# An audio tower on eight cores: keys and queries of four heads projected as even and odd columns, the rotary mixing product replaced by sums and differences

## The chip, the cores and the metric

One Trainium2 chip, all eight cores. The batch of 16 is divided: each core computes two items from start to end on its own, with its own copy of all weights, and no core talks to another. The time is device microseconds of the slowest core. A profile is one execution; its rows are those of the slowest core (core 2 before).

## The reference, cut to what matters

A convolution front end turns x (16, 64, 2048) into h (16, 128, 1024): 128 tokens per item, width 1024. Then

```python
h = h + attention(layernorm(h))     # 16 heads of 64, causal, rotary on all 64 columns
h = h + ffn(layernorm(h))           # router: top 16 of 64 experts of rank 8

def _rotate_every_two(x):           # swaps neighbours, without a sign
    r = jnp.stack((x[..., 1::2], x[..., ::2]), axis=-1)
    return r.reshape(x.shape)
q, k = (x * cos + _rotate_every_two(x) * sin for x in (q, k))
logits = jnp.einsum('bhqd,bhkd->bhqk', q, k)
out = softmax(causal(logits) / 8) @ v @ Wo
```

For the even and odd columns e and o of a head, the sum of the rotated pair is (e + o)(cos + sin) and the difference is (e - o)(cos - sin). A score is half the sum of the products of the sums plus half those of the differences; the factor 0.5 is in the scale of the softmax.

## The kernel before, in words

Every fp32 operand of a large product is split in an fp16 high and an fp16 low part, scaled by a power of two, and three products are made: high with high, high with low, low with high (`steps_of`). ScalarE (ACT) makes the high part of a weight piece of 128x2048 (L441), VectorE (DVE) the low part in two halves (L1278, `weight_half(step, half)`), and ScalarE also squares each piece (L463), from which TensorE (PE, `total`) and VectorE (`kq_scale`, `one_scale`) make the scale. Pieces come through a ring of eight buffers, loaded by SyncE.

The order on each engine is written out by hand: each engine has one queue, and semaphores tie them. The stages of one core: convolution and norms; the layer norm and V projection; attention; output projection (`project_out(f, first, last)`: item and half f, pairs of heads first to last); second layer norm; router and experts (`score_experts`, `expand`, `contract`).

Attention before runs over eight pairs of heads j. `project_qk(j)` makes Q and K of two heads, 128 rows (2 heads x 64 columns) by 256 tokens each, in 48 matmuls of 256 columns. VectorE copies the result (`e_part`, L1367), TensorE multiplies it with a 128x128 fp32 matrix that gives sums and differences (`mix`, L859), VectorE multiplies by the table (`rotate`, L1374) and splits in high and low (`qk_part`, L1383 and L1149). `score(j)` then makes two mask matmuls (L870) and twelve of 64 rows x 128 columns (L713), the two heads in the two halves of the array's rows. Then `maxima(j)` on VectorE (L1389, L1392), `exps(j)` on ScalarE (L551), `invert(j)` on VectorE, `divide(j)` on GpSimd (L429), `transpose_p(j)` on TensorE (L887), `pt_part(j)` on ScalarE and VectorE, `weigh_v(j)` on TensorE (L713), `o_part(j)` on ScalarE and VectorE. TensorE's loop puts `mix(j)` and `score(j)` amid the projection of pair j+1, and VectorE's loop is

```python
for j in range(PAIRS - 1):
    maxima(j); e_part(j + 1); weight_half(3 + j, 1); invert(j)
    pt_part(j - 1); o_part(j - 2); rotate(j + 1); qk_part(j + 1)
    weight_half(4 + j, 0)
    ...
```

After attention VectorE runs `residual` (L1414), `token_moments`, `layer_norm` (L1246), the low parts of the expert weights, `xt_part` (L1149), `choose`, `gate_z`; TensorE runs the rest of `project_out`, `transpose_xn` (L786), `score_experts`, `expand`, `contract_high`, `contract_low`.

## Time and profile before

| | |
|---|---|
| median of 2 runs | 193.99 us (193.96 to 194.02) |
| the profiled execution: its time | 194.77 us |
| its span on core 2 (first to last instruction) | 193.0 us |
| spans of the other cores | 190.0 to 192.8 us |
| PE busy | 182.6 us (95%) |
| DVE busy | 156.1 us (81%) |
| ACT busy | 131.3 us (68%) |
| POOL busy | 15.4 us (8%) |
| mean granted TensorE clock, core 2 | 0.982 (1.000 on most cores) |

Busy shares are averages over all stages. The profiled execution's time is 1.8 us above its span, and 0.8 us above the median.

### The profile page before, as it was taken

How to read it: one execution, taken by the hardware profiler on the slowest of the kernel's cores; microseconds unless marked ns; L12 is line 12 of the kernel's file. 1: busy time of each engine (PE TensorE's matmuls, PEld its weight loads, DVE VectorE, ACT ScalarE, POOL GpSimd, SP SyncE). 2: the span in 40 equal slices, each digit the busy share in tenths (PEclk: the TensorE clock that was granted, in tenths of full speed). 3: DMA queues.
4: the chain of work that ended last, by engine and by line, in shares of the span. 5: the costliest groups of instructions: out<-in, count | busy, mean ns of one | idle time of the engine just before them, and what ended most of it. 6: DMA issues, size and time to landing. Idle time of an engine off the chain costs nothing.

```text
span 193.0 us, 3281 instructions; the slowest of 8 cores (190.0 to 193.0 us)
## 1 busy us (share of the span) xinstructions
PE 182.6 (95%) x1243; PEld 119.7 (62%) x1243; DVE 156.1 (81%) x327; ACT 131.3 (68%) x193; POOL 15.4 (8%) x30
## 2 busy tenths in 40 slices
PE   7799999999999999999999999999898999779994
PEld 2588887777544458768767787785443455344452
DVE  1989796688789998999898888788975799797642
ACT  4899495987979977978959868795585860281100
POOL 1000101031310000002202202021020100100000
PEclk9999999999999999999999999999999999998888
DMA  4999993000999699356234164300000000000022
GB/s 78 179 283 346 338 321 126 0 2 0 233 284 328 229 251 319 127 192 217 76 149 163 54 221 104 119 0 0 0 0 3 0 0 5 0 0 0 3 109 109
DMA packets 4831, 23.97 MB, mean 124 GB/s; under 512 B 768, under 2 KB 1408, under 8 KB 2256
## 3 DMA queue, kind: packets, MB, share of 16 engines
q1 hardware_dynamic: 4656, 23.54, 39.5%
q10 hardware_dynamic: 160, 0.23, 0.5%
q8 instruction: 10, 0.16, 0.4%
q14 instruction: 5, 0.04, 0.1%
HBM read 22.72 MB, written 1.05 MB: 123 GB/s over the span
## 4 chain that ended last, share of the span: by engine, by line
PE 57%; DVE 21%; issue 10%; ACT 8%; DMA 2%; ACTq 0%; POOLq 0%; POOL 0%; DVEq 0%
PE banks L707 23%; PE banks L733 6%; ACT prob L551 4%; PE banks L743 4%; PE banks L805 4%; PE banks L821 4%; PE banks L812 4%; DVE kq L1278 2%; DVE vo_lo L1278 2%; DMA xn<-token_w 2%; DVE mx L1389 2%; DVE qk L1374 2%; PE banks L1108 2%; PE banks L1118 2%; PE banks L1109 2%
## 5 line engine op out<-in xcount | busy, mean ns | idle before, releaser
L707 PE MATMUL banks<-xt_hi,kq 128*128 128x256 f16 x256 | 45.4, 273 | 0.0
L463 ACT ACTIVATE square_out<-raw 128x2048 bf16<-128x2048 f32 x20 | 38.2, 1909 | 0.3
L707 PE MATMUL banks<-xt_lo,kq 128*128 128x256 f16 x128 | 34.9, 273 | 0.0
L1278 DVE SCALAR_TENSOR_TENSOR kq<-raw,scl,kq 128x1024 f16<-128x1024 f32 (+1 forms) x20 | 29.7, 1492 | 0.5 <-ACT kq L441 0.2
L707 PEld LDWEIGHTS banks<-xt_hi,kq 128*128 128x128 f16 x256 | 25.2, 98 | 5.7 <-issue 1.7
L441 ACT ACTIVATE kq<-raw,scl 128x2048 f16<-128x2048 f32 x12 | 23.8, 2001 | 3.9 <-DVEq L1314 2.6
L1278 DVE SCALAR_TENSOR_TENSOR vo_lo<-raw,scl,vo_hi 128x1024 f16<-128x1024 f32 (+1 forms) x14 | 19.8, 1430 | 0.0
L551 ACT ACTIVATE prob<-banks,nb,unscale 128x128 f32<-128x128 f32 x32 | 14.2, 454 | 8.1 <-DVE nb L1392 8.1
L441 ACT ACTIVATE vo_hi<-raw,scl 128x2048 f16<-128x2048 f32 x8 | 15.8, 2005 | 2.0 <-DVEq L1331 2.0
L733 PE MATMUL banks<-split,cwh_dup 128*128 128x512 f32 (+1 forms) x63 | 14.8, 376 | 1.1 <-DVE split L1149 1.1
L707 PEld LDWEIGHTS banks<-xt_lo,kq 128*128 128x128 f16 x128 | 12.5, 98 | 3.5 <-issue 2.3
L429 POOL TENSOR_TENSOR pn<-prob,rinv 128x512 f32<-128x512 f32 x8 | 8.3, 1039 | 78.9 <-DVE rinv L1399 78.9
L707 PE MATMUL banks<-vo_hi,o_hi 128*128 128x512 f16 x32 | 12.2, 380 | 1.5 <-DVE vo_lo L1278 0.8
L733 PEld LDWEIGHTS banks<-split,cwh_dup 128*128 128x128 f32 x63 | 10.9, 189 | 3.5 <-DVE split L1149 1.4
L707 PE MATMUL banks<-vo_hi,o_lo 128*128 128x512 f16 x32 | 12.1, 379 | 0.0
L707 PE MATMUL banks<-vo_lo,o_hi 128*128 128x512 f16 x32 | 12.1, 379 | 0.0
L421 POOL TENSOR_TENSOR rstd<-var,half_neg 128x1 f32<-128x1 f32 x8 | 6.3, 784 | 70.1 <-DVE var L1176 43.2
L441 ACT ACTIVATE xt_hi<-banks 128x512 f16<-128x512 f32 x8 | 4.3, 594 | 10.7 <-PE banks L786 10.7
L441 ACT ACTIVATE pair<-xs 64x512 fp32r<-64x512 f32 (+7 forms) x14 | 9.5, 689 | 0.8 <-DMA xs<-x 0.5
L707 PE MATMUL banks<-kq,xt_hi 128*128 128x512 f16 x32 | 9.7, 387 | 0.0
L859 PE MATMUL banks<-e,cst 128*128 128x512 f32 x16 | 8.5, 616 | 0.6 <-DVE e L1367 0.5
L743 PE MATMUL banks<-pair,cwl_pair 128*128 128x512 f32 x32 | 8.6, 397 | 0.0
(175 smaller groups left out, 361.7 us busy)
## 6 DMA issues: line engine op xcount, KB each, us to landing
raw<-w_all SPq DMA_DIRECT2D x20, 1024.0 KB, 8.5
out<-raw SPq DMA_DIRECT2D x3, 256.0 KB, 2.1
cst<-const SPq DMA_DIRECT2D x1, 320.0 KB, 7.4
xs<-x SPq DMA_DIRECT2D x1, 259.2 KB, 6.6
xs<-x SPq DMA_DIRECT2D x2, 128.0 KB, 5.1
out<-raw SPq DMA_DIRECT2D x2, 128.0 KB, 1.9
xs<-x SPq DMA_DIRECT2D x1, 252.8 KB, 7.5
xn<-token_w ACTq DMA_DIRECT2D x1, 128.0 KB, 3.5
```

Source lines behind the costliest of these rows:

```text
L429: pool.tensor_tensor(out=pn[:, :, :], in0=prob[:, :, :], in1=rinv[:, :].unsqueeze(2).to_broadcast([P, NH, P]), op=ALU.mult).then_inc(divid ...
L441: return act.activation(dst, src, ACT.Copy, **kw)
L463: act.activation(square_out[:, :], raw[piece % RING][:, :], ACT.Square, accum_out=sq[:, sq_col(piece):sq_col(piece) + 1]).then_inc(squared, 1)
L551: act.activation(prob[:, c, :], s_ps[:, hh, b * P:(b + 1) * P], ACT.Exp, bias=nb[:, c:c + 1], scale=u_exp[j // 2], accum_out=rsum[:, c:c + ...
L707: last = pe.matmul(o, l, r, start=first, stop=end)
L733: pe.matmul(dst, cwh_dup[:, k * H:(k + 1) * H], split[b][:, c0 + k:c1 + k], start=(k == 0 and c0 % BLK == 0), stop=False)
L743: last = pe.matmul(conv_ps[b][blk], cwl_pair[:, m * H:(m + 1) * H], pair[b][:, t0 + 2 * m:t0 + 2 * m + BLK], start=False, stop=(m == 3))
L805: pe.matmul(v_ps[b, f], xt_hi[:, k, tokens], vo_hi[:, c:c + BLK], start=k == 0, stop=False)
L812: pe.matmul(v_ps[b, f], xt_lo[:, k, tokens], vo_hi[:, c:c + BLK], start=False, stop=False)
L821: last = pe.matmul(v_ps[b, f], xt_hi[:, k, tokens], vo_lo[:, c:c + BLK], start=False, stop=k == KC - 1)
L859: pe.matmul(mix_ps, mix32, e32[:, :], start=True, stop=True).then_inc(mixed, 1)
L1278: return dve.scalar_tensor_tensor(out=dst, in0=src, scalar=scl[:, scale_col:scale_col + 1], in1=hi, op0=ALU.mult, op1=ALU.subtract)
```

## The change: what it does

Attention now runs over four groups of four heads (n). The columns of the key and query weights are laid out anew on the host: of each 256 columns (four heads) the 128 even ones first, then the 128 odd ones. `project_qk(n, which)` makes K (0) or Q (1) of four heads: 24 matmuls of 256 columns for the even columns in bank 0, 24 for the odd ones in bank 1. ScalarE copies the even half (`e_part`), VectorE adds and subtracts the odd half from PSUM (two operations of 256 columns), multiplies both by their tables in one operation of 512, and splits them. The mixing product and its matrix are gone. `score(n)` makes four mask matmuls and 48 matmuls of 32 rows x 128 columns for four heads, in four banks. `qk_hi` and `qk_lo` are single; `prob`, `mx`, `nb`, `rsum` and `rinv` are double. The order of the weight halves, squares and totals is written anew on all engines, and small accumulators change banks. Further on, the low parts of the first expert weights are made in halves and moved ahead of the layer norms they used to follow, `one_scale` of the last weights comes after `xt_part`, `square(19)` ahead of `xt_part`, and `project_out` is cut elsewhere.

```diff
@@ ScalarE
-                    act.wait_ge(qk_made, 2 * (n - 1))
+                    act.wait_ge(qk_made, 2 * (n - 2) + which + 1)
...
+            def e_part(n, which):
+                i = 2 * n + which
+                act.wait_ge(e_made, i + 1)
+                if i > 0:
+                    act.wait_ge(summed, i)
+                copy(even[:, :], qk_ps[0][:, which * GT:(which + 1) * GT]).then_inc(e_copied, 1)
...
             kq_weight(1, 0)
+            e_part(0, 0)
             square(9)
+            kq_weight(1, 1)
+            e_part(0, 1)
             square(10)
-            kq_weight(1, 1)
+            kq_weight(2, 0)
             square(11)
+            kq_weight(2, 1); e_part(1, 0); exps(0); exps(1); pt_part(0); e_part(1, 1)
+            square(12); o_part(0); pt_part(1); kq_weight(3, 0)
+            square(13); square(14); e_part(2, 0); o_part(1); exps(2); exps(3); pt_part(2)
+            e_part(2, 1); kq_weight(3, 1); o_part(2); pt_part(3); square(15)
+            square(16); o_weight(0); e_part(3, 0); o_part(3); exps(4); exps(5); pt_part(4)
+            e_part(3, 1); o_weight(1); o_part(4); pt_part(5); o_weight(2)
+            o_weight(3); o_part(5); exps(6); exps(7); pt_part(6); square(17); o_part(6)
...
@@ TensorE
+            def project_qk(n, which, between={}):
+                i = 2 * n + which
+                pe.wait_ge(kq_low, i + 1)
+                for odd in range(2):
+                    if i > 0:
+                        pe.wait_ge((e_copied, summed)[odd], i)
+                    dst = qk_ps[odd][:, which * GT:(which + 1) * GT]
+                    for k in range(KC):
+                        if (odd, k) in between:
+                            between[odd, k]()
+                        c = k * KQ_COLS + odd * P
+                        last = products(dst, [...], start=k == 0, stop=k == KC - 1)
+                    last.then_inc((e_made, qk_made)[odd], 1)
-            def mix(j):
-                pe.matmul(mix_ps, mix32, e32[:, :], start=True, stop=True).then_inc(mixed, 1)
             def score(n):
+                pe.wait_ge(qk_low, 2 * n + 2)
+                for h in range(4):
+                    pe.matmul(s_ps[:, h, 0:GT], ident_bf[:, :], mask..., start=True, stop=False)
                 for b in range(B):
+                    for h in range(4):
+                        r = slice(h * HC, (h + 1) * HC)
+                        pairs = [(parts(qk_hi, qk_lo, r, sd, 1, t), parts(qk_hi, qk_lo, r, sd, 0, t))
+                                 for sd in range(2)]
+                        sums_of.append((s_ps[:, h, t], pairs, False, b == B - 1))
+                    last = together(sums_of)
...
+            for n in range(1, QUADS):
+                j = 2 * n - 2
+                inside = {(1, 1): partial(score, n - 1)}
+                if n == 2:
+                    inside[1, 0] = partial(weigh_v, 1)
+                if n == 3:
+                    inside[0, 6] = lambda: total(o_total, O_PIECES, o_totalled, (o_low, 3))
+                    inside[1, 4] = partial(weigh_v, 3)
+                project_qk(n, 0, inside)
+                inside = {(1, 0): partial(transpose_p, j), (1, 4): amid_odd}   # weigh_v(j), transpose_p(j + 1)
+                project_qk(n, 1, inside)
+            project_out(0, 0, 2); project_out(1, 0, 2); weigh_v(5); score(QUADS - 1)
+            project_out(0, 2, 4); project_out(1, 2, 4); project_out(2, 0, 2); transpose_p(6)
+            project_out(2, 2, 4); weigh_v(6); transpose_p(7)
+            project_out(0, 4, 6); project_out(1, 4, 6); weigh_v(7); total(a_total, ...)
+            project_out(0, 6, 7); project_out(1, 6, 7); project_out(0, 7, 8); project_out(1, 7, 8)
+            project_out(2, 4, PAIRS)
...
@@ VectorE
+            def qk_part(n, which):
+                i = 2 * n + which
+                dve.wait_ge(qk_made, i + 1)
+                dve.wait_ge(e_copied, i + 1)
+                dve.tensor_tensor(out=sums[:, 0, :], in0=even[:, :], in1=odd, op=ALU.add)
+                dve.tensor_tensor(out=sums[:, 1, :], in0=even[:, :], in1=odd, op=ALU.subtract).then_inc(summed, 1)
+                dve.tensor_tensor(out=both, in0=both, in1=rot..., op=ALU.mult).then_inc(rotated, 1)
+                dve.tensor_copy(qk_hi[:, :, which, :], sums[:, :, :]).then_inc(qk_high, 1)
+                subtract(qk_lo[:, :, which, :], sums[:, :, :], qk_hi[:, :, which, :]).then_inc(qk_low, 1)
...
             kq_weight(1, 0)
+            qk_part(0, 0); kq_scale(2); weight_half(3, 0); weight_half(3, 1)
+            qk_part(0, 1); weight_half(4, 0); maxima(0); maxima(1); weight_half(4, 1); invert(0)
+            qk_part(1, 0); kq_scale(3); invert(1); pt_part(0); weight_half(5, 0); o_part(0)
+            weight_half(5, 1); pt_part(1)
+            qk_part(1, 1); weight_half(6, 0); maxima(2); maxima(3); o_part(1); weight_half(6, 1); invert(2)
+            qk_part(2, 0); invert(3); pt_part(2); weight_half(7, 0); o_part(2); pt_part(3)
+            qk_part(2, 1); weight_half(7, 1); one_scale(O_, ...); maxima(4); maxima(5); weight_half(8, 0)
+            o_part(3); invert(4); qk_part(3, 0); invert(5); weight_half(8, 1); pt_part(4); o_part(4); pt_part(5)
+            qk_part(3, 1); weight_half(9, 0); weight_half(9, 1); o_part(5); maxima(6); maxima(7)
+            weight_half(10, 0); invert(6); weight_half(10, 1); invert(7); pt_part(6); ...
             token_moments(B)
+            a_half(0, 0)
             layer_norm(B)
-            ab_weight(a_hi, a_lo, A_PIECES, A_, aw_high, aw_low, 0)
+            a_half(0, 1)
...
             residual(1, 0)
-            ab_weight(a_hi, a_lo, A_PIECES, A_, aw_high, aw_low, 1)
+            a_half(1, 0)
             residual(1, 1)
             token_moments(B + 1)
+            a_half(1, 1)
...
             choose(0)
-            one_scale(B_, b_total, b_totalled, b_scaled, A_, u_ab, SCALING)
             xt_part(B + 1, 0)
             xt_part(B + 1, 1)
+            one_scale(B_, b_total, b_totalled, b_scaled, A_, u_ab, SCALING)
```

## Rows read from the trace of the kernel before

**Rows 1.** Stretch of 20 us amid attention: busy time of each engine, granted clock, DMA share.

```profile
100.00:120.00 20.00, 19.75 (x191) 15.32 (x189) 17.86 (x31) 17.33 (x38) 3.12 (x3) 1.00 0.38 122
```

**Rows 2.** Timeline of TensorE, one pair of heads: start, duration, line, operation, count, idle before.

```profile
113.60 0.38 PE L870 MATMUL banks<-mask_bf,ident_bf 128*128 128x256 bf16 x2
...
113.91 0.23 PE L713 MATMUL banks<-qk_hi 64*128 64x128 f16 x2
...
114.20 0.22 PE L713 MATMUL banks<-qk_hi,qk_lo 64*128 64x128 f16 x2
...
114.36 0.28 PE L707 MATMUL banks<-xt_hi,kq 128*128 128x256 f16 x1
114.47 0.27 PE L707 MATMUL banks<-xt_lo,kq 128*128 128x256 f16 x1
...
115.02 0.60 PE L887 MATMUL banks<-cst,pn 128*128 128x128 f32 x4
...
116.01 0.39 PE L929 MATMUL banks<-sq,cst 128*128 128x4 f32 x2
...
116.90 1.02 PE L859 MATMUL banks<-e,cst 128*128 128x512 f32 x2
117.76 0.27 PE L707 MATMUL banks<-xt_hi,kq 128*128 128x256 f16 x1
```

**Rows 3.** Timeline of VectorE, one pair of heads.

```profile
106.60 0.69 DVE L1389 TENSOR_REDUCE mx<-banks 128x4 f32<-128x512 f32 x1
...
107.46 0.68 DVE L1367 COPY e<-banks 128x512 f32<-128x512 f32 x1
...
110.58 0.41 DVE L1149 TENSOR_TENSOR o_lo<-banks,o_hi 128x256 f16<-128x256 f32 x1
110.92 0.68 DVE L1374 TENSOR_TENSOR qk<-banks,cst 128x512 f32<-128x512 f32 x1
...
112.70 1.28 DVE L1278 SCALAR_TENSOR_TENSOR kq<-raw,scl,kq 128x1024 f16<-128x1024 f32 x1
```

**Rows 4.** Timeline of ScalarE, the same pair.

```profile
107.59 0.46 ACT L551 ACTIVATE prob<-banks,nb,unscale 128x128 f32<-128x128 f32 x1 [0.96 <-DVE nb L1392]
...
109.34 0.60 ACT L441 ACTIVATE pt_hi<-banks 128x512 f16<-128x512 f32 x1
109.82 0.40 ACT L441 ACTIVATE o_hi<-banks 128x256 f16<-128x256 f32 x1
110.08 2.03 ACT L441 ACTIVATE kq<-raw,scl 128x2048 f16<-128x2048 f32 x1
111.98 1.93 ACT L463 ACTIVATE square_out<-raw 128x2048 bf16<-128x2048 f32 x1
```

**Rows 5.** Timeline of TensorE where attention begins.

```profile
71.12 0.28 PE L707 MATMUL banks<-xt_hi,kq 128*128 128x256 f16 x1
```

**Rows 6.** Timeline of VectorE, the operation ahead of its first attention work.

```profile
75.70 0.75 DVE L1278 SCALAR_TENSOR_TENSOR gr_lo<-g,scl,gr_hi 128x512 f16<-128x512 f32 x1
```

**Rows 7.** Timeline of ScalarE, the operation behind the high part of key piece 1.

```profile
75.74 1.89 ACT L463 ACTIVATE square_out<-raw 128x2048 bf16<-128x2048 f32 x1
```

**Rows 8.** Timeline of TensorE: first router score, and what follows 24 of them.

```profile
160.25 0.19 PE L707 MATMUL banks<-gr_hi,xt_hi 128*128 128x64 f16 x1
...
160.94 0.59 PE L707 MATMUL banks<-kq,xt_hi 128*128 128x512 f16 x2
```

**Rows 9.** Timeline of VectorE after attention.

```profile
149.71 0.75 DVE L1414 SCALAR_TENSOR_TENSOR h_res<-banks,unscale,h_res 128x512 f32<-128x512 f32 x1 [1.21 <-PE banks L707]
...
154.02 1.00 DVE L1246 TENSOR_SCALAR xn<-h_res,ln_mv,rstd 128x512 f32<-128x512 f32 x2 [0.66 <-POOL rstd L421]
...
167.42 0.16 DVE L1268 TENSOR_REDUCE sqt<-banks 128x1 f32<-128x2 f32 x1
...
168.86 1.29 DVE L1149 TENSOR_TENSOR xt_lo<-banks,xt_hi 128x512 f16<-128x512 f32 x2
```

**Rows 10.** Timeline of TensorE: the second item's router scores.

```profile
170.20 0.20 PE L707 MATMUL banks<-gr_hi,xt_hi 128*128 128x64 f16 x1 [1.58 <-DVE xt_lo L1149]
```

More of the change, by code:

```diff
@@ L102, in audio_tower_kernel @@
     cst = sb("cst", [P, 5 * P], F32)
-    ident, rot, ones, mask32, mix32 = (cst[:, i * P:(i + 1) * P] for i in range(5))
+    ident, ones, mask32 = (cst[:, i * P:(i + 1) * P] for i in (0, 3, 4))
+    rot = cst[:, P:3 * P].rearrange("p (sd t) -> p sd t", sd=2)
     mask_bf = sb("mask_bf", [P, P], BF16)
@@ L662, in _ @@
             square(18)
+            square(19)
             def gate_exps(b):
@@ L708, in products, with together @@
                 return last
-            def both_heads(sums):
+            def together(sums):
                 for two in zip(*(steps_of(*s) for s in sums)):
@@ L865, in score @@
+            def score(n):
+                pe.wait_ge(qk_low, 2 * n + 2)
+                if n > 0:
+                    pe.wait_ge(exp_made, n * 2 * NH)
                 else:
@@ L900, in weigh_v @@
                         sums.append((o_ps[hh * HD:(hh + 1) * HD, b * P:(b + 1) * P], [(v, p)], True, True))
-                    last = both_heads(sums)
+                    last = together(sums)
                 last.then_inc(o_made, 1)
@@ new lines, in _ @@
+            project_out(0, 0, 2)
+            project_out(1, 0, 2)
+            weigh_v(5)
+            score(QUADS - 1)
+            project_out(0, 2, 4)
+            project_out(1, 2, 4)
+            project_out(2, 0, 2)
+            transpose_p(6)
+            project_out(2, 2, 4)
+            weigh_v(6)
+            transpose_p(7)
+            project_out(0, 4, 6)
+            project_out(1, 4, 6)
+            weigh_v(7)
+            total(a_total, A_PIECES, a_totalled, (exp_made, PAIRS * NH))
@@ L1521, in _ @@
             router_weight()
[L1522 removed]
             kq_weight(1, 0)
[L1524 to L1525 removed]
+            qk_part(0, 0)
+            kq_scale(2)
             weight_half(3, 0)
[L1527 to L1551 removed]
@@ L1552, in _ @@
-            maxima(PAIRS - 1)
+            weight_half(3, 1)
+            qk_part(0, 1)
+            weight_half(4, 0)
+            maxima(0)
+            maxima(1)
+            weight_half(4, 1)
+            invert(0)
+            qk_part(1, 0)
+            kq_scale(3)
+            invert(1)
+            pt_part(0)
+            weight_half(5, 0)
+            o_part(0)
+            weight_half(5, 1)
+            pt_part(1)
+            qk_part(1, 1)
+            weight_half(6, 0)
+            maxima(2)
@@ new lines, in _ @@
+            maxima(3)
+            o_part(1)
+            weight_half(6, 1)
+            invert(2)
+            qk_part(2, 0)
+            invert(3)
+            pt_part(2)
+            weight_half(7, 0)
+            o_part(2)
+            pt_part(3)
+            qk_part(2, 1)
+            weight_half(7, 1)
+            one_scale(O_, o_total, o_totalled, o_scaled, V_, u_vo, 1.0)
+            maxima(4)
+            maxima(5)
+            weight_half(8, 0)
+            o_part(3)
+            invert(4)
@@ L1553, in _ @@
+            qk_part(3, 0)
+            invert(5)
+            weight_half(8, 1)
+            pt_part(4)
+            o_part(4)
+            pt_part(5)
+            qk_part(3, 1)
+            weight_half(9, 0)
+            weight_half(9, 1)
+            o_part(5)
+            maxima(6)
+            maxima(7)
+            weight_half(10, 0)
+            invert(6)
             weight_half(10, 1)
-            pt_part(PAIRS - 2)
-            o_part(PAIRS - 3)
+            invert(7)
+            pt_part(6)
@@ L1556, in _ @@
             weight_half(11, 0)
-            invert(PAIRS - 1)
-            o_part(PAIRS - 2)
+            o_part(6)
             weight_half(11, 1)
-            pt_part(PAIRS - 1)
+            pt_part(7)
             one_scale(A_, a_total, a_totalled, a_scaled, None, None, None)
-            o_part(PAIRS - 1)
+            o_part(7)
             residual(0, 0)
```

323 lines of the change are left out of this document (127 added, 196 removed).

## The prediction

> **What bounds the kernel now.** I read the busy shares first (PE 95%), then a stretch amid attention, then the timelines of the engines over one pair of heads. Between 100 and 120 us PE is busy for 19.75 of 20 us, DVE for 17.86, ACT for 17.33 [rows 1]. So PE is the bound there, with two engines close behind. One pair on PE takes 7.9 us: 48 projection matmuls at 0.109 (5.25), the score 0.76 (113.60 to 114.36), transposes and weighing of v 0.99 (115.02 to 116.01), mixing 0.86 (116.90 to 117.76) [rows 2]. DVE's pair holds some 6.7 us of work, summed from the prices below. After attention the bound changes: from the first residual at 149.71 DVE runs on almost without a gap until PE's router scores for the second item at 170.20, which waited 1.58 us for it [rows 9, 10]. Behind that PE leads again.
>
> **The prices.** Steps are from start to start; on DVE and ACT a next start lies about 0.08 ahead of an end (low part of o: 0.41 long, next start after 0.34 [rows 3]), so where one row alone stands I take its duration less 0.08. A matmul of 512 columns is taken at twice the 0.109 of one of 256 (114.36 to 114.47 [rows 2]).
> - PE: mixing goes, 8 x 0.86 = 6.9 us of the bounding engine.Projection stays at 384 matmuls.
> - The score of four heads, S: before, two pairs cost 2 x 0.76 = 1.52, each time 0.31 for two masks and 0.45 for six groups of two; groups follow at 0.058 (five steps in 0.29) [rows 2]. Now four masks take 0.53 and there are 12 groups of four. If four matmuls in different row strips share 0.058 as two do, S = 0.53 + 12 x 0.058 + 0.1 for the change back = 1.3. If small matmuls come no closer than one per 0.029 (24 of 64 columns in 0.69 [rows 8], and 0.058 for two above), S = 0.53 + 48 x 0.029 + 0.1 = 2.0. If four strips don't overlap at all, S = 0.53 + 48 x 0.058 + 0.1 = 3.4. Both rows can also be the columns streaming, so they don't decide between 1.3 and 2.0; I take the middle, 1.65, and keep the ends.
> - DVE per unit (n, which), Q: sum and difference of 256 columns with PSUM, priced as the low part of o, 0.34 each; 0.1 for the wait on them; multiply, cast and subtract stay at 1.78 (110.92 to 112.70). Q = 2.6 until the low part is there, against 0.60 + 1.78 before: 0.2 more per unit. The multiply now reads SBUF, not PSUM; no row has that form, so I bound its change by nothing and by the half of a 512-column step: -0.3 to +0.3 a unit, and take 0.
> - Unchanged: maxima of two pairs 2 x 0.86; a weight half 1.2; o 0.34; pt 0.6, as the copy of as many columns; one scale 1.44 (167.42 to 168.86), inverting 0.15 as its first small step [rows 3, 9]. On ACT: four exps 1.75, pt 0.48, o 0.26, a high part 1.90, a square 2.0; the new copy of 256 columns as o, 0.3 (at most 0.4) [rows 4].
> - Layout, tables, banks and DMAs: same sizes and counts, nothing. Double `prob` and `rinv`: `exps` no longer wait for `divide`; no row shows such a wait as last, so nothing.
>
> On the score the skill has a rule for either end. "Start-to-start never drops below ≈25 ns however small N is" (the Trainium skill, TensorE: Matmul & The Clock Gate, section on the gap of 56 ns): by it S would be 0.53 + 48 x 0.025 + 0.1 = 1.8, an estimate. The same page's part on packing small matmuls has tiles in different row strips start about 4 ns apart, which is the end at 1.3. The rows show two of them starting within 0.02 us of each other, which is with the second rule, but no four.
>
> **The new queues, by hand.** Two of the new waits couple the engines. The odd half of a projection unit waits for the sums of the unit before (`summed`), and everything of PE queues behind it. And `score(n)` waits for the low parts of both units, while DVE can do only one weight half before it waits for `scores`.
>
> First score. PE starts unit 0 at 71.12 [rows 5], ends it at 76.5, and ends unit 1 at 82.2, 0.4 of it a wait for the total behind `square(9)`, now behind the high part ending 75.74 [rows 7] and a copy. DVE is free at 76.4 [rows 6]: two weight halves to 78.8, Q to 81.4, scale to 82.8, two halves to 85.25, Q: the low part of unit 1 is there at 87.95. PE has ended its even half of unit 2 at 84.8, waits until 86.0 for the sums, and until 87.95 for the score: 2.8 us lost on the engine that bounded before.
>
> Score 0 to 1: S, then DVE alone: maxima 1.72, half 1.2, invert 0.15, Q 2.6, scale 1.4, invert 0.15, pt 0.6, half 1.2, o 0.34, half 1.2, pt 0.6, Q 2.6 = 13.8, with 0.1 of latency 13.9. 15.5 in all.
> Score 1 to 2: S, then PE's odd rest 2.3, even half 2.6, transposes 0.53 (0.60 long); ACT pt 0.5, copy 0.3, high part 1.9 (it stands behind both); DVE half 1.2, o 0.34, pt 0.6, Q 2.6, latencies 0.3 = 13.2. 14.85.
> Score 2 to 3: S; DVE's maxima begin 0.4 late behind one more half and a scale, end 2.1 after the score; it waits 0.3 for the first output weight (ACT); half, o: 1.5; 0.8 for the exps, which stand behind that weight and a copy; invert, Q, invert, half, pt: 4.7; then PE weighs and transposes 1.0, four k of projection 1.3, two `project_out` blocks 2.6, weighs 0.5: 14.85. 16.5.
> So a score comes each 15.6 us, as two pairs did before (15.7). The freed 1.7 us of PE a round becomes waiting.
>
> Score 3 starts at 87.95 + 15.5 + 14.85 + 16.5 = 134.8. From there PE: S, nine `project_out` blocks (6 x 1.3 + 3 x 0.65 = 9.75), two transposes and weighings 2.0, a total 0.15, and 1.6 of waits (exps, the half ahead of `pt_part(7)`, `one_scale` ahead of `o_part(7)`): first residual at 150.1, against 149.71: +0.4.
>
> After it. DVE took 20.5 us to PE's step at 170.20. Two waits of 0.66 for GpSimd's root [rows 9] are now filled by weight halves (-1.3), four halves in place of two wholes +0.25, `one_scale` leaves the path -1.44 (it then stands ahead of `gate_z`, hidden under PE's 0.7 of router scores and twelve matmuls of 512 columns, 2.6). `square(19)`, 2.0, now stands ahead of ACT's `xt_part`: ACT is through at 158.3 where the transposes are there at 157.9, +0.4. That is -2.1. Beyond, PE's work is the same.
>
> Sum: +0.4 - 2.1 = -1.7. The profiled execution would go from 194.77 to 193.1; from the median, 193.99 - 1.7 = **192.3 us**. If the covers fail: the root waits return with 1.3, the scale with 1.44. With S at 1.3, 4 x 0.35 less: 190.9; at 2.0: 193.7. That is its own range.
>
> **Rivals.**
> 1. PE stays the bound. If DVE and ACT have more slack than my queues say, a round costs PE's own sum: 96 x 0.109 + S + 2 x 0.99 = 14.1, not 15.6: three rounds save 4.6, and the time is 187.7. For it: busy 17.86 of 20 on DVE leaves 2.1. Against: the round through DVE is a chain with PE in it, so slack doesn't add up. Its sign would be PE without a wait ahead of the scores 1 to 3.
> 2. Slower: four 32-row matmuls don't run together in `score`. S = 3.4 instead of 1.65, four times, 7.0 us: 199.3. It decides (2%) from S = 3.05. For it: no row shows a 32-row matmul or a strip that starts at row 96. Against: two 64-row ones overlap completely.
> 3. The queues hold worse than I laid them: each of ACT's new copies behind a 2 us square or high part costs half of one (1 us) in half of the eight units, +4: 196.3. For it: `e_part(3, 0)` stands behind `square(16)` and an output weight. Against: in my schedule it is just in time.
>
> **How the numbers follow.** This kernel's measurement tells a change from none at about 2%, 3.9 us: faster is under 190.1, slower above 197.9. Forecast 192.3: 0.47. Rival 1, and half-way to it: 0.28, nearly all of it faster. Rival 2: 0.08. Rival 3: 0.17, most of it within 2%. With S at its low end a little of the forecast gets near the line. Faster 0.30, same 0.60, slower 0.10. The range reaches half-way into rival 1 and to rival 3: 188.7 to 196.3.
>
> **What the profile after would show.** Right: PE idle for 2 to 3 us before the first score near 85 to 88; scores about 15.6 apart; sums of 0.41 each; S near 1.65; DVE's first `layer_norm` without a root wait; the first residual near 150, the router scores of item 2 near 168.5. Wrong if PE runs through attention without waits, if S is near 3.4, or if ACT is what the sums wait for. Of the clock: core 2's mean was 0.982 of full where most cores had 1.000, and its span lies 2 to 3 us above theirs; the prediction leaves that as it is, and a core that keeps or loses the clock would move the time by about as much.

## The result, and the profile after

The changed kernel takes 196.72 us (median of 17 runs, 195.71 at the least), the kernel before 194.28 on the same chip (16 runs). The ratio is 1.0119, 95% interval 1.0089 to 1.0148: slower by 1.2%, some 2.3 us, still within 2% of no change. The forecast was 1.7 us faster, and the range ended at 196.3. Executions in which a whole die ran at a lower clock and took several per cent longer are left out of all ratios.

The page of the changed kernel, profiled at 196.59 us: span, busy shares, and the chain that ended last by engine.

```profile
span 194.8 us, 3458 instructions; the slowest of 8 cores (193.5 to 194.8 us)
PE 174.8 (90%) x1323; PEld 116.6 (60%) x1323; DVE 158.1 (81%) x339; ACT 134.1 (69%) x201; POOL 19.2 (10%) x30
PE 44%; DVE 35%; issue 9%; ACT 5%; DMA 3%; POOL 2%; POOLq 1%; ACTq 0%; DVEq 0%
```

PE's share of the chain fell from 57% to 44%, DVE's rose from 21% to 35%. PE was relieved as planned, and waits for DVE took its place.

The head ends at 70.7 to 73.3 us, differently from core to core and run to run in both kernels. So stages are compared from PE's first projection matmul of attention on, "t = 0" below. On cores at full clock:

| us behind t = 0 | before | after | predicted |
|---|---|---|---|
| scores 0, 1, 2, 3 | | 17.0, 32.9, 47.4, 64.5 | 16.8, 32.3, 47.2, 63.7 |
| first residual | 78.6 | 81.3 | 79.0 |
| router scores, item 2 | 99.1 | 100.1 | 97.4 |
| last matmul | 116.1 | 118.3 | 114.4 |

The whole of attention in one row each (stretch, its length, busy time of PE, PE's loads, DVE, ACT, POOL, granted clock, DMA share, GB/s), core 0, from t = 0 to the first residual, before and then after:

```profile
72.00:150.60 78.60, 76.48 (x703) 55.36 (x703) 68.19 (x142) 60.47 (x112) 8.31 (x8) 1.00 0.32 110
```

```profile
72.36:153.63 81.27, 71.19 (x789) 53.13 (x789) 69.83 (x150) 62.93 (x120) 10.23 (x8) 1.00 0.35 108
```

PE's busy time fell by 5.3 us, its idle time rose from 2.1 to 10.1. VectorE is not full either: from score 2 to the first residual it idles 7.4 of 33.8 us (core 0), 4.5 of it for results of ScalarE. So what takes the time there is a chain through several engines, and not VectorE's work alone.

PE in the changed kernel, slowest core, around its first and its second score; this answers [rows 2]:

```profile
87.59 0.28 PE L742 MATMUL banks<-xt_hi,kq 128*128 128x256 f16 x1 [0.94 <-DVE sums L1407]
...
89.50 1.00 PE L890 MATMUL banks<-mask_bf,ident_bf 128*128 128x256 bf16 x4 [1.41 <-DVE qk_lo L1171]
...
106.36 0.61 PE L890 MATMUL banks<-mask_bf,ident_bf 128*128 128x256 bf16 x4 [0.30 <-DVE qk_lo L1171]
106.90 0.23 PE L748 MATMUL banks<-qk_hi 32*128 32x128 f16 x4
106.96 0.22 PE L748 MATMUL banks<-qk_lo,qk_hi 32*128 32x128 f16 x4
...
107.68 0.28 PE L742 MATMUL banks<-xt_hi,kq 128*128 128x256 f16 x1
```

The first score stands behind two waits, 2.35 together. There four masks take 1.00, where at 106.36 they take 0.61: the clock has fallen. A score of four heads takes 1.32 (106.36 to 107.68), and four 32-row matmuls share 0.06.

Two more waits of PE on the same core, between score 3 and the first residual, and VectorE's longest there:

```profile
140.25 0.38 PE L742 MATMUL banks<-vo_hi,o_hi 128*128 128x512 f16 x1 [0.87 <-DVE vo_lo L1300]
145.55 0.66 PE L908 MATMUL banks<-cst,pn 128*128 128x128 f32 x4 [0.83 <-POOL pn L432]
146.88 0.69 DVE L1171 TENSOR_TENSOR pt_lo<-banks,pt_hi 128x512 f16<-128x512 f32 x1 [1.71 <-ACT pt_hi L444]
```

VectorE, same core: the new steps of a unit, alone at 87.57 and beside GpSimd's division at 95.74 (compare [rows 3]), a weight half at 99.90; then GpSimd's own rows.

```profile
86.79 0.41 DVE L1406 TENSOR_TENSOR sums<-even,banks 128x256 f32<-128x256 f32 x1
87.12 0.41 DVE L1407 TENSOR_TENSOR sums<-even,banks 128x256 f32<-128x256 f32 x1
87.57 0.69 DVE L1410 TENSOR_TENSOR sums<-sums,cst 128x512 f32<-128x512 f32 x1
...
95.74 0.96 DVE L1410 TENSOR_TENSOR sums<-sums,cst 128x512 f32<-128x512 f32 x1
...
99.90 1.70 DVE L1300 SCALAR_TENSOR_TENSOR kq<-raw,scl,kq 128x1024 f16<-128x1024 f32 x1
```

```profile
95.12 1.04 POOL L432 TENSOR_TENSOR pn<-prob,rinv 128x512 f32<-128x512 f32 x1 [36.87 <-DVE rinv L1432]
99.48 1.04 POOL L432 TENSOR_TENSOR pn<-prob,rinv 128x512 f32<-128x512 f32 x1 [3.33 <-DVE rinv L1432]
...
143.51 1.99 POOL L432 TENSOR_TENSOR pn<-prob,rinv 128x512 f32<-128x512 f32 x1 [10.68 <-DVE rinv L1432]
```

The multiply costs 0.27 more when it starts under a division, the weight half 0.42 more, and a division that starts under a weight half takes 1.99 instead of 1.04 (two of the eight do). In the kernel before no division meets a weight half; there it runs beside steps that read one operand from PSUM, and neither is slowed (only a cast was, once, 0.75 for 0.43), as here on its core 2:

```profile
93.99 1.04 POOL L429 TENSOR_TENSOR pn<-prob,rinv 128x512 f32<-128x512 f32 x1 [5.27 <-DVE rinv L1399]
94.22 0.69 DVE L1149 TENSOR_TENSOR pt_lo<-banks,pt_hi 128x512 f16<-128x512 f32 x1 [0.31 <-ACT pt_hi L441]
94.83 0.68 DVE L1374 TENSOR_TENSOR qk<-banks,cst 128x512 f32<-128x512 f32 x1
```

Behind attention, VectorE and then TensorE (compare [rows 9, 10]):

```profile
158.27 1.27 DVE L1300 SCALAR_TENSOR_TENSOR kq<-raw,scl,kq 128x1024 f16<-128x1024 f32 x1
159.99 1.00 DVE L1268 TENSOR_SCALAR xn<-h_res,ln_mv,rstd 128x512 f32<-128x512 f32 x2 [0.44 <-POOL rstd L424]
```

```profile
173.58 0.20 PE L742 MATMUL banks<-gr_hi,xt_hi 128*128 128x64 f16 x1 [0.55 <-DVE xt_lo L1171]
...
185.32 1.47 PE L1141 MATMUL banks<-kq,raw 128*128 128x512 f16 x6 [0.80 <-DVE kq L1300]
```

GpSimd's root, before and after:

```profile
153.44 0.55 POOL L421 TENSOR_TENSOR rstd<-var,half_neg 128x1 f32<-128x1 f32 x1 [9.35 <-DVE var L1228]
```

```profile
158.43 1.52 POOL L424 TENSOR_TENSOR rstd<-var,half_neg 128x1 f32<-128x1 f32 x1 [11.04 <-DVE var L1250]
```

The weight half of 1.27 stands inside the root wait, but 0.44 of wait is left behind it: the root now starts 0.16 after the half and takes 1.52 instead of 0.55, ending 0.41 after the half ends. PE's wait for the router scores fell from 1.58 to 0.55. A new one of 0.80, for the second expert weight's low part, has come up ten us later.

The granted clock differs between cores in that first stretch. Core 5 and then core 0, the same columns:

```profile
86.00:88.00 2.00, 1.06 (x9) 0.55 (x7) 1.97 (x4) 2.00 (x2) 0.00 (x0) 1.00 0.00 0
88.00:90.00 2.00, 0.59 (x4) 0.39 (x4) 1.93 (x4) 2.00 (x3) 0.00 (x0) 0.89 0.44 111
90.00:92.00 2.00, 2.00 (x52) 1.35 (x51) 0.69 (x2) 0.39 (x2) 0.00 (x0) 0.50 0.96 393
92.00:94.00 2.00, 2.00 (x15) 1.62 (x14) 1.93 (x5) 1.06 (x5) 0.00 (x0) 0.75 0.08 29
...
86.00:88.00 2.00, 1.04 (x8) 0.44 (x6) 1.97 (x4) 2.00 (x3) 0.00 (x0) 1.00 0.03 8
88.00:90.00 2.00, 0.60 (x8) 0.37 (x12) 1.93 (x4) 2.00 (x4) 0.00 (x0) 1.00 0.97 266
90.00:92.00 2.00, 2.00 (x61) 1.77 (x61) 1.66 (x4) 0.45 (x3) 0.00 (x0) 1.00 0.73 254
```

With the same waits core 5 falls to 1.2 GHz (0.50) just behind them and core 0 stays at 2.4. Six of eight cores did as core 5 in this execution; their score 1 comes 0.7 to 1.0 later, and nothing behind it gives that back. It comes on top of the table. So the stages say some 3.2 us on the slowest core, 2.2 and up to 1.0 of clock, where the ratio says 2.3. The two need not agree: the head's end varies, and in some executions of the kernel before, the profiled one among them, two cores run at a clock of 0.81 behind 175 us and lose 2.6 us.

### The profile page after: what moved, and what is told of

Same layout as the page of the kernel before. It is cut to its first block, busy times and chain, and to the rows that moved or that the text cites. A ratio compares the mean times of both kernels' runs of the same rounds, so it can differ in the third digit from the quotient of the medians.

```text
span 194.8 us, 3458 instructions; the slowest of 8 cores (193.5 to 194.8 us)
## 1 busy us (share of the span) xinstructions
PE 174.8 (90%) x1323; PEld 116.6 (60%) x1323; DVE 158.1 (81%) x339; ACT 134.1 (69%) x201; POOL 19.2 (10%) x30
## 4 chain that ended last, share of the span: by engine, by line
PE 44%; DVE 35%; issue 9%; ACT 5%; DMA 3%; POOL 2%; POOLq 1%; ACTq 0%; DVEq 0%
PE banks L742 13%; DVE kq L1300 7%; PE banks L768 6%; PE banks L778 4%; PE banks L840 4%; PE banks L856 4%; PE banks L847 4%; DVE sums L1410 3%; DMA xn<-token_w 3%; DVE vo_lo L1300 2%; DVE qk_lo L1171 2%; ACT kq L444 2%; PE banks L748 2%; DVE pt_lo L1171 2%; DVE qk_hi L1415 2%
## 5 line engine op out<-in xcount | busy, mean ns | idle before, releaser
L1300 DVE SCALAR_TENSOR_TENSOR kq<-raw,scl,kq 128x1024 f16<-128x1024 f32 x24 | 30.7, 1295 | 2.2 <-ACT kq L444 1.9
L432 POOL TENSOR_TENSOR pn<-prob,rinv 128x512 f32<-128x512 f32 x8 | 10.2, 1277 | 78.9 <-DVE rinv L1432 78.1
L444 ACT ACTIVATE vo_hi<-raw,scl 128x2048 f16<-128x2048 f32 x8 | 15.8, 1998 | 2.6 <-DVEq L1353 2.6
L424 POOL TENSOR_TENSOR rstd<-var,half_neg 128x1 f32<-128x1 f32 x8 | 8.2, 1027 | 71.0 <-DVE var L1198 44.6
L444 ACT ACTIVATE xt_hi<-banks 128x512 f16<-128x512 f32 x8 | 4.3, 595 | 10.2 <-PE banks L821 10.1
L515 ACT ACTIVATE g<-banks,gbias,gscale 128x1026 f32<-128x1026 f32 (+1 forms) x4 | 4.7, 1200 | 5.6 <-DVE gbias L1212 5.6
```

The costliest lines, as they stand in the source:

```text
L424: pool.tensor_tensor(out=rstd[:, i:i + 1], in0=var[:, i:i + 1], in1=half_neg[:, :], op=ALU.pow).then_inc(root_made, 1)
L432: pool.tensor_tensor(out=pn[:, :, :], in0=prob[j % 2][:, :, :], in1=rinv[j % 2][:, :].unsqueeze(2).to_broadcast([P, NH, P]), op=ALU.mult). ...
L444: return act.activation(dst, src, ACT.Copy, **kw)
L1300: return dve.scalar_tensor_tensor(out=dst, in0=src, scalar=scl[:, scale_col:scale_col + 1], in1=hi, op0=ALU.mult, op1=ALU.subtract)
```

## The experiments

Each ran beside the kernel before on the same chip; "ratio" is to that one. Stage times are us behind t = 0, of a core at full clock unless said otherwise.

### Where the first wait comes from

e1_weights_later moves the two weight halves of the second piece of quad 1 (the second group of four heads) behind VectorE's unit (0, 1), and the half after them behind the maxima, so that the first score's low part is there sooner:

```
             kq_scale(2)
-            weight_half(3, 0)
-            weight_half(3, 1)
             qk_part(0, 1)
-            weight_half(4, 0)
+            weight_half(3, 0)
+            weight_half(3, 1)
             maxima(0)
             maxima(1)
+            weight_half(4, 0)
             weight_half(4, 1)
```

> The changed kernel with one edit on VectorE: the two halves of key weight 3 go behind the sums of unit (0, 1), and the next two halves behind the maxima. Theory of the queues (VectorE's chain sets the distance of the scores): the first score comes 2.4 us earlier, but the halves it stood behind now stand in the round after it, so score 1 comes only about 1.3 us earlier (the wait of 1.31 that VectorE had before the first maxima is filled), and the end likewise; the fall of the clock at the first score goes too. Time 194.5 to 195.5 against 196.7. Rival (TensorE's waits simply add up): the whole 2.4 us reach the end, and the clock as well: 193 to 194. Rival (the wait costs nothing, other things make the kernel slow): no change, 196.7.

196.11 us, ratio 1.0113 (1.0041 to 1.0186). Score 0 came at 14.75 instead of 17.0, score 1 at 32.6 instead of 32.9, the last matmul 0.3 earlier. The 2.35 us of waiting were not saved, they moved; PE, core 0:

```profile
93.65 0.63 PE L908 MATMUL banks<-cst,pn 128*128 128x128 f32 x4 [1.24 <-POOL pn L432]
...
97.38 0.25 PE L748 MATMUL banks<-pt_hi,v_hi 128*64 128x128 f16 x2 [1.79 <-DVE pt_lo L1171]
```

The same VectorE work lies between the start and score 1 in either order. I had expected 1.3 us at score 1, from VectorE's wait of 1.31 ahead of the first maxima; but that row was core 5's, whose clock had fallen. On core 0 the wait is 0.30, and that is what the edit gained.

### Useless work on PE, and the clock

e2b_warm_first puts 36 matmuls of 128 columns that nobody reads (2.1 us) into the two waits ahead of the first score; e3b_filler puts 81 (4.6 us) into these and three later waits. `fill` runs ahead of the wait that PE would stand in anyway:

```
+            def fill(where, steps):
+                for i in range(steps):
+                    pe.matmul(bank(where)[:, 0:P], v_hi[:, 0, 0:P], v_hi[:, 0, 0:P], start=True, stop=True)
...
+                    if odd and i in FILL_SUMS:
+                        fill(6, FILL_SUMS[i])
...
+                fill(2, FILL_SCORE.get(n, 0))
+                pe.wait_ge(qk_low, 2 * n + 2)
```

> The changed kernel with 36 useless matmuls of 128 columns (2.1 us) on TensorE in its two waits before the first score, so that it is not idle there. Theory that the idle time makes the clock fall: all cores keep 1.000, and all are like the full-clock cores of the changed kernel (2.2 us slower than before from the start of attention to the last matmul); the time is 195.7. Rival (the fall has nothing to do with the waits): clocks as before, 196.7. If TensorE's work bounded here, 198.8.

> The changed kernel with 81 useless matmuls of 128 columns (4.6 us in all) on TensorE, ahead of the waits before scores 0 and 2 and before weighing 0 and 4. Theory of the queues (the freed time of TensorE has become waits): the end moves by less than 0.5 us from the run with only the first 36. Rival (TensorE is still the bound): 2.6 us more than that run, 198.5 to 199.

195.99 us (1.0058, 1.0016 to 1.0101) and 195.69 us (1.0058, 1.0019 to 1.0097). In both, all eight cores keep a mean clock of 0.998 or more, and all have score 1 at 33.0, the first residual at 81.3, the last matmul at 118.4: the figures of the full-clock cores of the changed kernel within 0.1. e3b, core 5, to set beside the rows above:

```profile
88.00:90.00 2.00, 1.82 (x64) 1.41 (x61) 1.93 (x3) 1.71 (x2) 0.00 (x0) 1.00 0.94 393
90.00:92.00 2.00, 2.00 (x33) 1.71 (x22) 1.67 (x5) 0.74 (x3) 0.00 (x0) 1.00 0.21 82
```

Two things follow. 4.6 us more of PE work, put where PE waited, cost nothing, so PE's own work is not what sets the distance of the scores. And the fall comes with PE's waits. One profile is little for that, as the fall is a matter of chance: e4 below has the same attention, and there one core of eight fell at the first score. But each execution lists the mean clock of every core. In those that the ratios count, it was 0.991 or less on 67 of 136 cores of the changed kernel, on none of 56 in e2b and on 2 of 80 in e3b. The ratio is half a per cent lower, which is also what 1.0 us on the slowest core would make. The intervals overlap, so that price rests on the traces.

### The new tail undone

e4_tail_undone puts back the order of before behind attention: whole expert weights, the last scale ahead of the second item's transposes, `square(19)` behind them.

```
             token_moments(B)
-            a_half(0, 0)
             layer_norm(B)
-            a_half(0, 1)
+            a_whole(0)
...
+            one_scale(B_, b_total, b_totalled, b_scaled, A_, u_ab, SCALING)
             xt_part(B + 1, 0)
             xt_part(B + 1, 1)
-            one_scale(B_, b_total, b_totalled, b_scaled, A_, u_ab, SCALING)
```

> The changed kernel with everything behind attention as before (whole weight pieces behind the layer norms, one_scale of the last weights ahead of xt_part, square 19 behind xt_part, the old cut). Theory: from the first residual to the second item's router scores 20.5 us again in place of 18.9 (+1.6), and the wait of 0.8 in the low part of the contraction goes (-1.0): in sum +0.6, 197.3. Rival (the new order behind attention is what made the kernel slower): 194 to 195.

196.96 us, ratio 1.0133 (1.0081 to 1.0184). Router scores of item 2 at 101.7, last matmul at 118.8. The new tail is worth 1.6 us at the router scores and 0.5 at the end: 1.1 of it is given back, as the scale that was moved and the weight behind it are now what the contraction waits for (the 0.80 above). These are readings of stages; the ratios of e4 and the changed kernel don't differ beyond their intervals. Seven of e4's eight cores fell to 0.50 for some 3.5 us at 97 to 99 us behind t = 0, behind a PE wait of 2.22 for the second item's norm. Their last matmul still came at 118.8, with that of the core that kept its clock, except on the one core that had also fallen at the first score (119.65). Where PE has to wait behind the fall anyway (1.58 on core 0), the fall cost nothing.

### Same work, other order

e5_retimed is e1 with two more moves: ScalarE's `kq_weight(3, 1)` ahead of squares 13 and 14, and VectorE's `pt_part(4)` ahead of a weight half and another half ahead of `o_part(4)`. e6_retimed_tail adds that `contract_low(0, ·)` does the first two k of both halves before it needs the last weight.

```
+            kq_weight(3, 1)
             square(13)
-            square(14)
...
-            kq_weight(3, 1)
+            square(14)
...
-            weight_half(8, 1)
             pt_part(4)
+            weight_half(8, 1)
+            weight_half(9, 0)
...
-            contract_low(0, 0)
-            contract_low(0, 1)
+            contract_low(0, 0, 0, 2)
+            contract_low(0, 1, 0, 2)
+            contract_low(0, 0, 2)
+            contract_low(0, 1, 2)
```

> The changed kernel with three edits of order in attention: the halves of weight 3 behind the sums of unit (0, 1); ScalarE's high part (3, 1) ahead of squares 13 and 14; pt_part(4) ahead of weight_half(8, 1), and weight_half(9, 0) in VectorE's hole before o_part(4). Theory: the waits of TensorE named in the trace go one by one, 0.3 (first round), 0.8 (0.28 at weighing 2, 0.49 at score 2), 1.2 of the 1.61 at weighing 4, 0.87 behind score 3, so that the first residual comes 2.5 to 3.3 us earlier on full-clock cores: 192.5 to 194 in all. Rival (VectorE's work itself, not its order, is what fills these rounds): under 1 us.

> The retimed kernel, and the low part of the last contraction of item 0 in another order on TensorE: the first two k of both halves before the last two. Theory: half of the wait of 0.8 us for the last weights' low part goes, 0.4 us less than the retimed kernel. Rival: no difference, as something else is late next.

194.86 us (0.999, 0.9946 to 1.0033) and 194.57 us (0.9983, 0.9938 to 1.0027). e5: score 3 at 63.2 instead of 64.5, first residual at 79.0 instead of 81.3, last matmul at 116.05; e6: 115.6. So 2.3 us of the loss went with the order alone. Part of it may be contention (VectorE and GpSimd holding each other up) and not order as such: with `pt_part(4)` first, the division that took 1.99 at 130.84 takes 1.04, and of eight divisions one is still long. Four cores of e5 and three of e6 still fell in clock behind the waits of 1.24 and 1.79 and end 1.2 later.

e8_retimed_warm is e6 with 48 useless matmuls in those two waits.

```
             def transpose_p(j):
+                if j == 0:
+                    fill(6, 20)
...
+            FILL_WEIGH = {0: 28}
...
             def weigh_v(j):
+                if j in FILL_WEIGH:
+                    pe.wait_ge(exp_made, (j + 2) * NH)
+                    fill(2, FILL_WEIGH[j])
```

> The retimed kernel with the cut contract_low (e6_retimed_tail), and 48 useless matmuls of 128 columns (2.7 us of PE) in PE's two waits of the first round: 20 ahead of the first transposes (a wait of 1.25 us there), 28 ahead of the first weighing of v (1.79 us), none of them holding anything back if they fit the waits. Theory 1 (the cores with a clock of 0.991 lose 1.0 to 1.2 us because their clock falls to half behind those two waits, and the slowest core sets the time): all cores keep 1.00, last matmul 115.6 us behind the start of attention on every core, time about 0.8 below e6: 193.3 to 193.8, some 0.6 to 1.0 below before. Theory 2 (the clock falls for another reason, or those cores are slow by chance): four cores still read 0.991 and the time stays at 194.6. If the fillers are too long for the waits, score 1 comes later than 32.6 by what they overhang.

193.01 us, ratio 0.9965 (0.9945 to 0.9985): all cores at 0.998 or more, last matmul at 115.8 on each. Over the executions counted, 2 of 80 cores were at 0.991 or less, of e6's 25 of 64. It beats before by 0.35%.

### GpSimd's division beside VectorE

e9_small_pn is the changed kernel, e10_before_small_pn the kernel before, with the division of pairs 1 to 7 over 8 of 128 columns a head; the other columns keep what the first pair left, so the output is not the reference's.

```
-                pool.tensor_tensor(out=pn[:, :, :], in0=prob[j % 2][:, :, :],
-                                   in1=rinv[j % 2][:, :].unsqueeze(2).to_broadcast([P, NH, P]),
+                w = P if j == 0 else 8
+                pool.tensor_tensor(out=pn[:, :, 0:w], in0=prob[j % 2][:, :, 0:w],
+                                   in1=rinv[j % 2][:, :].unsqueeze(2).to_broadcast([P, NH, w]),
```

> The changed kernel, where GpSimd's division (pn) after the first pair works on 8 of 128 columns a head (the rest of pn keeps what the first pair left, so the output is not the reference's); semaphores and order are unchanged. It takes GpSimd's 1.04 us off the chain seven times and takes away what VectorE shares with it. Theory A (contention between GpSimd and VectorE is a term that I left out): the multiply falls back from 0.95-0.99 to 0.69 in every unit, the weight half at 1.70 back to 1.28, and as VectorE's queue fills the rounds, score 3 comes 1.5 to 2 us earlier and the first residual 2.5 to 3.5 earlier: 193 to 194.5. Theory B (VectorE has slack where they meet, only PE's two waits on pn count): score 3 0.5 earlier, the first residual 1 earlier, about 195.5.

> The same cut of pn in the kernel before. Its PE was busy 19.75 of 20 us amid attention, so if PE bounds there the shorter division and an undisturbed VectorE give nothing amid the rounds, and at most some tenths at its end: 193.5 to 194.5, the first residual 78.2 to 78.6 behind the start of attention. If VectorE bounded the kernel before as well, it gains as much as the changed one does in e9 (2 us or more).

e9: 195.5 us, ratio 1.0099 (1.006 to 1.0138); score 3 at 63.8 (0.7 earlier), first residual at 79.8 and last matmul at 116.8 (1.5 earlier). The clock fell on six cores again, in part before score 1 and in part before score 3. e10: 194.55 us, ratio 1.0024 (0.9988 to 1.0059), every stage within 0.05 of before. The groups by shape between 84 and 150 us of core 0 (busy, mean ns, idle ahead), first of the changed kernel, then e9, then before:

```profile
L1300 DVE SCALAR_TENSOR_TENSOR kq<-raw,scl,kq 128x1024 f16<-128x1024 f32 x10 | 13.1, 1322 | 1.4 <-ACT kq L444 1.3
L1410 DVE TENSOR_TENSOR sums<-sums,cst 128x512 f32<-128x512 f32 x7 | 5.7, 811 | 0.2
```

```profile
L1301 DVE SCALAR_TENSOR_TENSOR kq<-raw,scl,kq 128x1024 f16<-128x1024 f32 x10 | 12.7, 1279 | 1.6 <-ACT kq L445 1.5
L1411 DVE TENSOR_TENSOR sums<-sums,cst 128x512 f32<-128x512 f32 x7 | 5.1, 730 | 0.2
```

```profile
L1278 DVE SCALAR_TENSOR_TENSOR kq<-raw,scl,kq 128x1024 f16<-128x1024 f32 x9 | 11.5, 1278 | 0.1
L1374 DVE TENSOR_TENSOR qk<-banks,cst 128x512 f32<-128x512 f32 x7 | 4.8, 682 | 0.0
```

The multiply that reads PSUM was not slowed, the one that reads two operands in SBUF is, and shortening the division, which gives before nothing, gives the changed kernel 1.5 us. That is not the price of contention: the edit also shortens the division itself, and it leaves GpSimd's share of the contention in. The division of 8 columns takes 0.24 alone and 1.19 when it starts under a weight half; e9, core 0:

```profile
140.28 1.25 DVE L1301 SCALAR_TENSOR_TENSOR vo_lo<-raw,scl,vo_hi 128x1024 f16<-128x1024 f32 x1
140.45 1.19 POOL L433 TENSOR_TENSOR pn<-prob,rinv 128x32 f32<-128x32 f32 x1 [11.48 <-DVE rinv L1433]
142.50 0.24 POOL L433 TENSOR_TENSOR pn<-prob,rinv 128x32 f32<-128x32 f32 x1 [0.86 <-PE banks L909]
```

The 0.95 of being held is the same as in 1.99 less 1.04. (e9's first division is whole, hence a mean of 730 and not 690.)

### VectorE relieved

e11_light_dve (on the changed kernel) and e12_before_light (on before) compute the low part of the weights of quads 2 and 3 and of the output weights for a quarter of the columns.

```
-                    c = slice(half * PIECE // 2, (half + 1) * PIECE // 2)
+                    c = slice(half * PIECE // 2, half * PIECE // 2 + (PIECE // 2 if n < 2 else PIECE // 8))
```

> The changed kernel, where VectorE computes the low part of the weights of quads 2 and 3 of q and k and of the output weights for only a quarter of the columns (the others keep what the buffers held, so the output is not the reference's): 16 halves at some 0.3 instead of 1.2 us, 14 us of VectorE's work off, none off PE or ScalarE. Theory 1 (VectorE's queue is what fills a round, PE's saved work turned into waiting for it): rounds come near PE's own sum of 13.8 (96 matmuls at 0.109, S 1.3, 2.0 of transposes and weighing): scores 1 to 3 at about 31, 45.5 and 60.5 instead of 32.9, 47.4 and 64.5, first residual 75 to 77 instead of 81.3, time 190 to 192.5. Theory 2 (a chain through ScalarE or the latencies of handovers fills it): under 1.5 us of gain, PE's waits named after ScalarE's copies or high parts.

> The counterpart of e11_light_dve: the same low parts (weights of quads 2 and 3 of q and k, output weights) for a quarter of their columns, on the kernel before; the output is not the reference's. 14 us less of VectorE's work. Theory 1 (PE bounds the attention of before): scores and the first residual stay within 0.5 us, time 193.3 to 194, so that with VectorE relieved the changed kernel (191.95) beats it by about 1.5 to 2 us. Theory 2 (VectorE or its handovers bound before too): the first residual 2 us or more earlier, and the changed kernel's gain in e11 says nothing of the change.

e11: 191.95 us, ratio 0.9901 (0.987 to 0.9933); scores at 17.0, 32.4, 46.2, 61.7, first residual at 76.6, last matmul at 113.6. e12: 192.91 us, ratio 0.9899 (0.9827 to 0.9971); first residual at 76.4, last matmul at 113.9. A short half took 0.48 to 0.53, not 0.3, so about 12 us came off VectorE. Attention of core 0 from t = 0 to the first residual, e11 and then e12:

```profile
71.22:147.81 76.59, 70.60 (x789) 53.29 (x789) 57.96 (x149) 62.77 (x120) 8.62 (x8) 1.00 0.31 110
```

```profile
71.14:147.53 76.39, 75.77 (x703) 55.63 (x703) 55.83 (x141) 60.50 (x112) 8.33 (x8) 1.00 0.38 114
```

In the changed kernel the first residual comes 4.7 us earlier, and PE still idles for 6.0, 3.9 of it up to score 1, where the weights were left whole. From score 1 to 2 PE has 0.1 of idle and the round takes 13.7 us, rival 1's sum with S as measured (13.8); from score 2 to 3 it idles 1.2 again and the round takes 15.5. The shorter halves also hold GpSimd for less (its busy time is 8.62 here, 10.23 in the changed kernel), so part of the 4.7 may be contention. Before gained 2.2 too, against what I expected: its waits for VectorE (0.71 and 0.80 near its last pair) shrank to one of 0.26, and PE then idles 0.6. Between the two relieved kernels the intervals don't decide, and the predicted advantage of 1.5 to 2 us of the changed one isn't there.

### The tail alone

e7_before_tail has the attention of before, the changed kernel's order behind it, and e6's cut of `contract_low`.

```
             residual(0, 1)
             token_moments(B)
+            a_half(0, 0)
             layer_norm(B)
-            ab_weight(a_hi, a_lo, A_PIECES, A_, aw_high, aw_low, 0)
+            a_half(0, 1)
```

> The kernel before with its attention untouched, and the changed kernel's order behind attention alone (halves of the two expert weights in VectorE's root waits, the last scale behind the second item's transposes) with contract_low(0, .) cut after two k of both halves as in e6. Theory 1 (the tail is the part of the change that gains, the attention the part that loses): router scores of item 2 at 97.5 instead of 99.08 behind the start of attention, last matmul 115.2 instead of 116.13, time 0.9 below before, ratio 0.995; that is also some 0.5 below e8_retimed_warm (last 115.76), so that the attention of before is still the better one. Theory 2 (the tail gains only together with the changed attention, as squares 18 and 19 and the weights stand elsewhere in ScalarE's queue): under 0.3 us, a new wait of PE or VectorE for ScalarE near 150 to 160.

192.6 us, ratio 0.9918 (0.9888 to 0.9948). Router scores at 97.6, behind a PE wait of 0.15, last matmul at 115.2 on all cores, 0.9 less than before and 0.6 less than e8. The root takes 1.52 here as well, with before's attention, so it is the half ahead of it that holds it. It is the fastest complete kernel of the study. The time fell by 1.5, more than the stages show; in the profiled run of before two cores also lost 2.6 us to a clock of 0.81 behind 175 us and in that of e7 none, but no run ties that to the tail.

## Why the prediction was wrong

It was wrong in sign. On cores at full clock the end came 3.9 us later than forecast (118.3 against 114.4), and a clock fall on six of eight cores added up to 1.0. No single term did it: what failed in most steps is that engine times were taken as they are alone and waits as those named, where the new order makes VectorE and GpSimd hold each other up and opens waits that the queues did not have. By its own steps:

- **The rounds, +0.8.** The idea held: PE is not the bound, waits 2.35 us ahead of the first score (2.8 predicted), and a score comes each 15.8 us (15.6). The rounds measured 15.9, 14.5 and 17.1 against 15.5, 14.85 and 16.5, although S came out at 1.32, not 1.65. Taken with that S, they were 0.7 too short, right, and 0.9 too short. What I left out stands in VectorE's rows: the multiply and the weight half beside GpSimd's division. The multiply's change was bounded by -0.3 to +0.3 and taken at 0; alone it is 0 (0.69), beside a division +0.27 to +0.30, in about three of seven units, so the bound held and the choice didn't. e9, with shorter divisions, has score 3 0.7 earlier. The change made a multiply with one operand in PSUM into one with both in SBUF, and so exposed it; that weight halves now meet divisions comes from the new order.
 The Trainium skill has the rule (SBUF — State Buffer, section on who interferes with whom): a VectorE instruction with two SBUF inputs contends with a GpSimd instruction that reads SBUF, and the later one waits. The trace agrees in kind: the weight half at 99.90 began 0.62 before the division's recorded end and took 0.42 longer, and in the other order a division and a root that started under a weight half ended 0.9 and 0.41 behind its end. It spoke against this change and was not weighed.
- **Score 3 to the first residual, +1.4.** I had 1.6 us of waits in 15.3; it took 16.7. With S as measured and the other PE terms as they were, waits and handovers came to 3.5. Of the three waits that I named, the exps' was 0.26, `one_scale`'s 0.39, and the one ahead of `pt_part(7)` did not come. Two that I had at nothing were not: 0.87 for the low part of the output weights and 0.83 for a division of 1.99 ahead of the transposes of pair 6. e5's order removes the first and 0.9 of the stretch, e9 the second and 0.8.
- **Behind it, -1.6 instead of -2.1.** The root waits were to go whole; 0.44 of each remained. The half was taken as a cover for a root of unchanged length, and it holds the root up instead (1.52, not 0.55): the same contention as above, left out again. The rest came out 0.4 better. `one_scale` left the path as said.
- **"Beyond, PE's work is the same", +1.1.** PE's work was the same, its wait wasn't. I costed moving `one_scale(B_)` by the cover in front of it and didn't ask what stands behind it: the second expert weight's low part, which `contract_low(0, 0)` needs. e4 gives the 1.1 back, e6 0.4 of it.
- **The clock, up to +1.0 on the slowest core.** I put waits of 2.8 us onto PE and left the clock "as it is". e2b and e3b remove the fall, and e8 turns e6's 1.2 us on three cores into nothing.
- **S.** Between 1.3 and 2.0 I took the middle; it is the low end. Four matmuls share 0.06. Of the Trainium skill's two rules (TensorE: Matmul & The Clock Gate), the trace agrees with the one on packing; the floor of ≈25 ns between starts does not hold here for matmuls in different row strips, as 0.06 for four is 0.015 each.

Rival 1 had the right price of a round without waits, but even with VectorE relieved one round of three came to it, and the relieved kernel before was as fast (e11, e12). Rival 2 fell with S. Rival 3 gave 196.3, nearest to the time, which was luck: ScalarE's copies were late once (a wait of 0.36), not in half of the units; the price came from contention, order, tail and clock, each too small to be a rival and all of one sign.

What stays open: what contention costs in all, as e9 removes only VectorE's share of it and shortens the division besides, and how far e9's gain and that of e5's order overlap; no kernel had both. No experiment took the halves out of the roots' way alone. Nor is it settled why two cores kept the clock in the same waits.

## To carry to other kernels

Before taking work off the busiest engine, sum the next engine's queue through one full round with the new steps in it; here VectorE had 17.86 of 20 us already, and the 5.3 us that PE gave up became 8.0 us more of waits. A vector step moved from a PSUM operand to two SBUF operands must be priced beside whatever GpSimd runs at that time, and a short GpSimd step beside the VectorE step ahead of it: a wait for GpSimd filled with VectorE work of two SBUF operands was filled only in part here. When work is moved off a path, ask who consumes what stands behind its new place, and when waits are put onto PE, some cores may lose clock, as here; useless matmuls in a wait that was there anyway cost nothing.

## What the runs showed of the hardware

- Four matmuls of 32 rows in four row strips share 0.06 us, as two of 64 rows do: 12 such groups in 0.68 us.
- VectorE's multiply of 512 columns: 0.69 us with both operands in SBUF, 0.95 to 0.99 when it starts under GpSimd's division; GpSimd's division 1.04 alone, 1.99 when it starts under a weight half. A division of 8 columns a head goes from 0.24 to 1.19 and a root from 0.55 to 1.52 in the same place, each held up by 0.95 to 0.97 whatever its own length, and each ending behind the half by its own time less 0.13 to 0.14.
- PE waits of 0.94 and 1.41 us close together were followed by a fall to 1.2 GHz on six of eight cores (0.89, 0.50 and 0.75 of full in three stretches of 2 us on core 5) and by none on two, in the same execution; in e4, with the same waits, by a fall on one of eight. A single wait of 2.22 us in e4 went with a fall on seven of eight.
- Useless matmuls in such waits: 0.991 or less on none of 56 cores (e2b), 2 of 80 (e3b) and 2 of 80 (e8), against 67 of 136 (changed kernel) and 25 of 64 (e6) without them.
